# Attention scores and value products issued as four products on column tiles of 32

**Trace summary.** How to read it: one execution, slowest core, us unless ns; L and a number is a source line. 1 busy time by engine, 2 the same in 40 slices (tenths; PEclk the granted TensorE clock), 3 DMA queues, 4 the chain that set the end, 5 groups by cost and what they waited for, 6 DMA issues and landing times.

```text
span 2768.7 us, 64186 instructions
## 1 busy us (share of the span) xinstructions
PE 2618.6 (95%) x26081; PEld 1229.8 (44%) x26081; DVE 2358.9 (85%) x4336; ACT 2056.0 (74%) x3927; POOL 798.9 (29%) x730
## 2 busy tenths in 40 slices
PE   4899999999698999999999999999999999999977
PEld 3455555555352444444344443444444434444337
DVE  5799999999479888988988988889889898898933
ACT  4688888888564777777777777777777777777762
POOL 0566666666300221221212212112122121221210
PEclk6899999999898999999999999999999999999987
DMA  3000000000282011010010110101101001010003
GB/s 102 7 20 25 20 25 20 24 21 20 101 294 56 1 25 25 1 25 10 17 25 1 25 25 2 25 1 25 25 1 25 16 10 25 1 25 2 1 1 95
DMA packets 92602, 82.45 MB, mean 30 GB/s; under 512 B 61108, under 2 KB 82197, under 8 KB 91285
## 3 DMA queue, kind: packets, MB, share of 16 engines
q1 hardware_dynamic: 92085, 78.29, 10.8%
q10 hardware_dynamic: 224, 0.07, 0.0%
HBM read 39.60 MB, written 32.11 MB: 26 GB/s over the span
## 4 chain that ended last, share of the span: by engine, by line
PE 83%; DVE 7%; ACT 5%; issue 2%; DMA 1%; SPq 1%; POOL 0%; POOLq 0%; DVEq 0%; ACTq 0%
PE ps L1745 22%; PE ps L1696 20%; PE ps L1722 20%; PE ps L1528 3%; DVE arena L1192 3%; PE ps L1547 2%; PE ps L1520 2%; PE ps L1538 2%; PE ps L1559 2%; PE ps L1815 1%; ACT arena L773 1%; DVE arena L1301 1%; PE ps L1575 1%; PE ps L1598 1%; PE ps L1602 1%
## 5 line engine op out<-in xcount | busy, mean ns | idle before, releaser
L1301 DVE TENSOR_REDUCE arena<-ps 128x1 f32<-128x448 f32 x2800 | 1540.0, 613 | 177.0 <-PE ps L1696 175.3
L943 ACT ACTIVATE arena<-ps 128x512 f32<-128x512 f32 (+1 forms) x2464 | 1251.0, 610 | 321.8 <-PE ps L1722 314.0
L1696 PE MATMUL ps<-arena 96*128 96x448 f16 x2800 | 998.9, 357 | 15.2 <-DVE arena L1293 8.6
L1722 PE MATMUL ps<-arena 97*128 97x512 f16 x2800 | 936.5, 355 | 2.9 <-ACT arena L943 1.4
L1745 PE MATMUL ps<-arena 128*32 128x512 f32 (+2 forms) x7712 | 642.7, 441 | 0.8 <-ACT arena L930 0.8
L1722 PEld LDWEIGHTS ps<-arena 97*128 97x128 f16 x2800 | 249.7, 97 | 412.6 <-ACT arena L943 296.2
L1745 PEld LDWEIGHTS ps<-arena 128*32 128x32 f32 x7712 | 262.0, 109 | 350.7 <-ACT arena L943 200.5
L1696 PEld LDWEIGHTS ps<-arena 96*128 96x128 f16 x2800 | 273.8, 98 | 292.6 <-DVE arena L1301 134.1
L664 POOL CAST wsmall<-arena 128x512 f16<-128x512 f32 (+1 forms) x112 | 62.3, 556 | 1029.4 <-ACT arena L930 994.6
L601 POOL TENSOR_TENSOR arena<-arena 113x784 f32<-113x784 f32 x128 | 192.5, 1504 | 156.6 <-DVE arena L1168 156.6
L596 POOL TENSOR_TENSOR arena<-arena 113x784 f32<-113x784 f32 x128 | 192.5, 1504 | 86.3 <-DVE arena L1157 86.3
(11 more groups left out here) (189 smaller groups left out, 2678.1 us busy)
## 6 DMA issues: line engine op xcount, KB each, us to landing
arena<-qk_scratch SPq DMA_DIRECT2D x96, 196.0 KB, 4.0
qk_scratch<-arena SPq DMA_DIRECT2D x16, 448.0 KB, 5.5
arena<-ximg SPq DMA_DIRECT2D x16, 400.0 KB, 6.9
arena<-in_x SPq DMA_DIRECT2D x4, 1568.0 KB, 11.0
xa_scratch<-arena SPq DMA_DIRECT2D x32, 196.0 KB, 1.9
res_scratch<-arena SPq DMA_DIRECT2D x32, 196.0 KB, 2.0
arena<-xa_scratch SPq DMA_DIRECT2D x4, 1568.0 KB, 9.5
arena<-res_scratch SPq DMA_DIRECT2D x4, 1568.0 KB, 13.3
```

Of the source, the lines that this page charges most:

```text
L943: act.activation(pk[0:rows, x % DEPTH, QC * m:QC * m + n], ps[0:rows, w % SB, 0:n], ACT.Exp, scale=float(C) ** -0.5).then_inc(att["exp"], 1)
L1301: dve.tensor_reduce(mxp[0:rows, p, u:u + 1], ps[0:rows, MB + m, 0:KN], AX_X, ALU.max)\
L1696: pe.matmul(ps[:, MB + m_, 0:KN], q2[p][0:96, T * t:T * t + T], k2[p][0:96, KN * m:KN * m + KN], start=True, stop=True).then_inc(att["scor ...
L1722: last = pe.matmul(ps[:, bank, at_ % QC:at_ % QC + chunk_cols(c)], k2[p][0:97, T * t:T * t + T], q2[p][0:97, QC * c:QC * c + chunk_cols(c) ...
```

**Timings so far.**

| what | value |
|---|---|
| median of three runs | 2769.89 us |
| profiled execution, its own time | 2770.49 us |
| its span | 2768.7 us |
| TensorE matmul busy | 2618.6 us, 95% |
| VectorE busy | 2358.9 us, 85% |
| ScalarE busy | 2056.0 us, 74% |
| GpSimd busy | 798.9 us, 29% |
| share of L1745, L1696, L1722 in the chain that ended last | 22%, 20%, 20% |

**Task.**

```python
t = _to_tokens(x)                       # (16, 3136, 32)
t = t + _L1_attn_ref(_ln_t(t), Wq, bq, Wk, bk, Wv, bv)

def _L1_attn_ref(x, Wq, bq, Wk, bk, Wv, bv):
    q = jnp.einsum('bsd,de->bse', x, Wq) + bq
    k = jnp.einsum('bsd,de->bse', x, Wk) + bk
    v = jnp.einsum('bsd,de->bse', x, Wv) + bv
    scores = jnp.einsum('bqd,bkd->bqk', q, k) / jnp.sqrt(32.0)
    attn = jax.nn.softmax(scores, axis=-1)
    return jnp.einsum('bqk,bkd->bqd', attn, v) + x
```

**Modification.** Every product of `produce`, `second_scores` and `out_values`, which had 128 output partitions at once, is issued as four products of 32 output partitions each, with the same moving operand and a quarter of the stationary one. The semaphore is raised by the last of the four.

```diff
@@ produce
-                pe.matmul(ps[:, MB + m_, 0:KN], q2[p][0:96, T * t:T * t + T], k2[p][0:96, KN * m:KN * m + KN],
-                          start=True, stop=True).then_inc(att["score1"], 1)
+                for g in range(4):
+                    last = pe.matmul(ps[C * g:C * (g + 1), MB + m_, 0:KN], q2[p][0:96, T * t + C * g:T * t + C * (g + 1)],
+                                     k2[p][0:96, KN * m:KN * m + KN], start=True, stop=True)
+                last.then_inc(att["score1"], 1)
@@ second_scores
-                    last = pe.matmul(ps[:, bank, at_ % QC:at_ % QC + chunk_cols(c)], k2[p][0:97, T * t:T * t + T], q2[p][0:97, QC * c:QC * c + chunk_cols(c)],
-                                     start=True, stop=True)
+                    for g in range(4):
+                        last = pe.matmul(ps[C * g:C * (g + 1), bank, at_ % QC:at_ % QC + chunk_cols(c)],
+                                         k2[p][0:97, T * t + C * g:T * t + C * (g + 1)],
+                                         q2[p][0:97, QC * c:QC * c + chunk_cols(c)], start=True, stop=True)
@@ out_values
-                        last = pe.matmul(ps[:, MB + m, (C + 1) * i:(C + 1) * (i + 1)], part[:, T * i:T * i + T], w[:, :],
-                                         start=(part is uh and w is wvh), stop=(part is ul))
+                        for g in range(4):
+                            last = pe.matmul(ps[C * g:C * (g + 1), MB + m, (C + 1) * i:(C + 1) * (i + 1)],
+                                             part[:, T * i + C * g:T * i + C * (g + 1)], w[:, :],
+                                             start=(part is uh and w is wvh), stop=(part is ul), skip_group_check=True)
```

**Predicted.** TensorE was taken to set the pace (398.8 of 400 us busy), with VectorE's floor about 10% below. The sum 2770 - 68 + 20 = 2722 us became 2715 us with part of the values hidden; range 2670 to 2790.

**Outcome.** Change in run time: -2.2%.

The kernel takes 2710.82 us, the median of four runs (2706.88 to 2714.67), against 2769.26 us before, now the median of four runs too: a ratio of 0.9784 with a 95% interval of 0.9772 to 0.9797, 58 us less. The profiled execution took 2706.88 us.

A forecast was written before the change was run, and what follows sets the result against it.

The forecast's parts named there:

- A product in four costs no more than a whole one: Score products on TensorE: four column tiles stream side by side, 448 columns taking 0.19 us as before and 512 columns 0.21 us.
- The feared 30 ns per group of four: Long products: each group of four costs 30 ns more than its stream, adding 144 us, about 2850 us; slower had chance 0.22.
- The loss at the changes, 84 us: Around the key sums: 0.09 us before and 0.12 us after them vanish, 0.21 us in each of 400 turns, 84 us.
- The 16 us given back to waits: Per turn 0.17 us counted, not 0.21 us (68 us, not 84): last product ends 0.03 us later, VectorE holds TensorE back.
- The 20 us for value products in four: Value products: 12 in 0.30 us become 48 bound by issue, 0.5 us, so 0.2 us more per chunk, about 20 us.
- the likeliest case: Whole kernel: 2715 us in place of the summed 2722 us, with part of the values hidden behind VectorE's work.

**Why the prediction was right.**

**The main cause.** TensorE lost about 0.1 us each time two successive products divided the array differently, and the kernel before did that twice in each of its 400 turns, around the key sums. With scores and values on the same column tiles of 32 as the key sums, those losses are gone. Three numbers show it. The time from the last score ahead of the key sums to the first behind them fell from 1.71 to 1.48 us. With only the second scores in four, so that the division changed at every score, the kernel took 3234.6 us, and each pair of scores 213 ns more. And with scores and values on two tiles of 64 beside key sums on tiles of 32, it took 2788.3 us against 2771.0 us for the kernel before on the same chip: nothing was gained, and the turns had their 1.71 us back. What the 0.1 us is made of the runs don't separate. Before the change the weights behind the key sums started to load only with their product (both at 1505.10 us); after it they load ahead of the product, beneath the last pass (1505.24 and 1505.45 us).

The Trainium skill, TensorEngine Tiling (Array Packing), section Key Properties, says that going over to another tiling mode drains TensorE, and that going to another tile of the same mode doesn't. This case agrees: 0.09 to 0.12 us at each change of the tile size, between products of f16 as between f16 and f32.

**A product in four costs no more than a whole one: right.** The prediction read it from the key sums, whose four f32 tiles already ran side by side. After the change the median distance of starts is 219 ns from a second score to the next first score and 193 ns from first to second, and it was 219 and 192 ns. The feared 30 ns per group of four, which would have made 2850 us, did not appear. (Its sum took 4,800 long products; there are 5,200, 175 first scores and 150 second scores of 512 columns in each of 16 images, which by the same sum makes 2858 us.)

**The loss at the changes, 84 us: right.** The key sums with the product ahead of them fell from 45.54 to 39.90 us per image, 5.64 us, or 90 us in 16 images; with each score dated by the last of its four products it is 4.77 us, or 76 us. In the usual turn, beside 92 ns on the way in and 117 ns on the way out, 21 ns went between the first two passes of the key sums (453 ns apart before, 432 ns after), which the prediction did not count.

**The 16 us given back to waits: VectorE was the wrong engine, and the size stays open.** The forecast took 16 us off for a later end of the last of four products and for VectorE holding TensorE back a little more. The step that failed is the one that named VectorE, 90% busy, as next in line. The idle time of TensorE's weight loads, by what ended it, from 1000 to 2500 us, before the change:

```profile
PEld ps L1722 <- ACT arena L943: 244.0, 845, 0.5
PEld ps L1696 <- DVE arena L1301: 100.1, 278, 0.4
```

and after it:

```profile
PEld ps L1725 <- ACT arena L943: 252.6, 869, 0.5
PEld ps L1697 <- DVE arena L1301: 8.3, 28, 0.4
```

What stood under VectorE's name nearly vanished, though VectorE had become busier (370.8 of 400 us): 278 waits in 1500 us are some 21 per image, close to one in each of 25 turns, where the division used to change behind the key sums. The first of each pair of lines, second scores waiting for a PSUM bank that ScalarE's exponential (0.61 us each) frees, stayed at 18.3 us per image. That ScalarE is what TensorE waits for late in a turn shows in another run: with one first score per turn made whole again, which loses 0.21 us in each turn, the kernel took 2751.3 us, only 40 us more than 2710.8 us, and those waits shrank from 869 to 332 in the same 1500 us. The engine whose share is highest need not be the one whose buffers run out first: ScalarE is 79% busy in that stretch (314.5 of 400 us), and its ring has three banks where VectorE's has four. How much was given back in all depends on the count. By the starts of all records the two stretches between scores grew by 1.03 and 0.15 us per image, 19 us in 16 images; by the last product of each group they grew by 0.17 and 0.12 us, 5 us.

**The 20 us for value products in four: too large.** They cost 0.59 us per image more than whole ones did, 9.5 us in all. The prediction took 10 ns for each product, from eight weight loads in 0.16 us, so 0.5 us for 48 where twelve whole ones took 0.3 us. From the first start to the last of a chunk, 48 products took a median of 375 ns and twelve whole ones 280 ns. The first six groups of four followed each other at 25 to 29 ns, as whole products do; from there on it was 33 ns or more, some 8 ns per product. So the price by the product that was feared is real, but it set in only halfway.

**The sum.** Per image 5.64 less 1.18 less 0.59 gives 3.87 us, 62 us in 16 images, against 3.86 us by the periods (112.30 and 108.44 us); the other count, 4.77 less 0.29 less 0.62, gives the same 3.86 us. The profiled executions differ by 63.6 us and the medians by 58 us. The mechanism and the 84 us were right. That 2715 us came out within 5 us of 2710.8 us is in part luck: the value products cost 10 us less than the 20 us of the sum, the likeliest case had taken 7 us of them as hidden without a number for it, and what was given back to waits was put down to an engine that did not take it.

**What to carry to other kernels.**

Before splitting or merging products by shape, count how often neighbours on TensorE divide the array differently: each change cost about 0.1 us here, so a stream that already has tiled products may gain from tiling the full-width ones too. For products of 448 and 512 columns that had no price here; products of 33 columns cost 0.59 us per image more in four, and were worth it for their neighbours alone (with them whole the kernel took 2720.6 us, not 2710.8 us). The tile size has to be the same across the stream, and a single odd product in the middle brings both losses back; an odd one placed where TensorE would wait anyway costs less (40 us of an expected 84 us here). Look for it in the distances of starts, since the busy share of TensorE was 99.7% with and without the losses.

**What the runs showed of the hardware.**

- The loss at a change of tile size was nearly the same in every case: 92 ns from the whole array into four f32 tiles, 100 ns into four f16 tiles, 117 and 113 ns back. From tiles of 64 to tiles of 32 it was the same 1.71 us from score to score. It hardly varied (from the last score to the key sums before the change, the 10th percentile and the median are 283 and 284 ns), which sets it apart from a wait for another engine.
- The profile puts the weight load's idle time ahead of the key sums down to ScalarE before the change (168.3 us in 480 waits from 1000 to 2500 us). After it those were 8.5 us in 28, though ScalarE's work was the same. Some of it only changed its name, as the idle time that ended in "issue" ahead of the same loads went from 87.3 to 139.6 us, but the two together fell from 255.6 to 148.1 us. A releaser named with a gap of constant length was not its cause.
- Very short products are bound by something other than their columns. Whole products of 33 columns followed each other at 25 ns. Groups of four such products on four tiles did so too for the first six groups (25 to 29 ns), which is four times the instructions in nearly the same time, and then slowed to 33 ns or more. The Trainium skill, TensorE: Matmul & The Clock Gate, section Measured speedup vs the span model, puts each further tile at about 4 ns; products of one group of second scores started a median of 5 ns apart here.
- TensorE's instruction stream nearly doubled (5.98 MB fetched in place of 3.38 MB), and no loss showed from it: the scores follow each other at the same distances.
